# A four-layer conditional residual stack: a new order of the first block's preparation on ACT, VectorE and TensorE

**Profiler page.** The page is one execution under the profiler, slowest core; times in us unless marked ns, Lnnn a source line. Parts: engine busy times, 40 slices in busy tenths (PEclk is TensorE's granted clock), DMA queues, the critical chain, the costliest instruction groups (busy, mean ns, idle before and its releaser), DMA issues.

```text
span 785.9 us, 14375 instructions
## 1 busy us (share of the span) xinstructions
PE 718.9 (91%) x3616; PEld 581.7 (74%) x3617; DVE 494.7 (63%) x910; ACT 301.6 (38%) x553; POOL 349.9 (45%) x486
## 2 busy tenths in 40 slices
PE   1688799999999999999999999999999999999962
PEld 1466687877878787887878787887878787877852
DVE  5567566666666657566666657565666657565553
ACT  4144333333343344334343344334343344333331
POOL 3788884634334153434335153434335153432343
PEclk9989999999999999999999999999999999999986
DMA  7954633525152432525252432526152433423231
GB/s 240 298 150 125 133 82 92 130 64 157 46 143 61 122 96 85 136 58 147 62 142 66 121 97 86 135 58 164 44 140 64 128 89 92 129 54 92 64 91 27
DMA packets 108648, 84.71 MB, mean 108 GB/s; under 512 B 54572, under 2 KB 95544, under 8 KB 108472
## 3 DMA queue, kind: packets, MB, share of 16 engines
q1 hardware_dynamic: 62712, 63.56, 28.9%
q10 hardware_dynamic: 45888, 20.59, 11.0%
HBM read 71.12 MB, written 12.32 MB: 106 GB/s over the span
## 4 chain that ended last, share of the span: by engine, by line
PE 68%; DVE 13%; issue 6%; POOL 4%; ACT 3%; DMA 3%; SPq 2%; ACTq 0%; DVEq 0%; POOLq 0%
PE bank L548 11%; PE bank L549 11%; PE bank L553 11%; PE bank L710 8%; PE bank L635 6%; PE bank L734 4%; PE bank L616 3%; PE bank L742 2%; DVE x L1315 2%; PE bank L691 2%; PE bank L687 2%; PE bank L688 2%; DVE x2p L1320 2%; PE bank L659 2%; PE bank L671 2%
## 5 line engine op out<-in xcount | busy, mean ns | idle before, releaser
L1287 DVE SCALAR_TENSOR_TENSOR hp<-bank,hp 128x512 fp32r<-128x512 f32 x128 | 87.6, 687 | 52.5 <-ACT hp L931 51.8
L931 ACT ACTIVATE hp<-bank 128x512 fp32r<-128x512 f32 x128 | 75.8, 594 | 113.5 <-PE bank L616 86.7
L1665 POOL TENSOR_TENSOR y<-x,adds 128x512 f32<-128x512 f32 x31 | 40.2, 1298 | 145.6 <-DVE x L1342 137.3
L548 PE MATMUL bank<-x1p,w_wi 128*128 128x512 f32 x256 | 103.9, 406 | 0.0
L549 PE MATMUL bank<-x1p,w_wi 128*128 128x512 f32 x256 | 102.1, 399 | 0.0
L553 PE MATMUL bank<-x1p,w_wi 128*128 128x512 f32 x256 | 102.0, 398 | 0.0
L549 PE MATMUL bank<-hp,w_wo 128*128 128x512 f32 x256 | 100.6, 393 | 0.0
L553 PE MATMUL bank<-hp,w_wo 128*128 128x512 f32 x256 | 100.5, 393 | 0.0
L548 PE MATMUL bank<-hp,w_wo 128*128 128x512 f32 x256 | 100.5, 393 | 0.0
L635 PE MATMUL bank<-hp,w_a 128*128 128x512 f32 x252 | 83.5, 412 | 0.8 <-DVE x L1315 0.6
L710 PEld LDWEIGHTS bank<-w_sub,x2p 128*128 128x128 f32 x496 | 65.2, 192 | 17.5 <-issue 15.9
(11 more groups left out here) (237 smaller groups left out, 1434.8 us busy)
## 6 DMA issues: line engine op xcount, KB each, us to landing
adds<-in_prof_adds SPq DMA_DIRECT2D x124, 128.0 KB, 2.9
w_a<-a_tables ACTq DMA_DIRECT2D x30, 320.0 KB, 4.4
w_b<-b_tables ACTq DMA_DIRECT2D x120, 80.0 KB, 2.4
out_rows<-y SPq DMA_DIRECT2D x128, 64.0 KB, 2.0
x_in<-in_x_rows SPq DMA_DIRECT2D x124, 64.0 KB, 1.9
sub_bias<-in_sub_b SPq DMA_DIRECT2D x124, 64.0 KB, 2.7
gains<-in_prof_g SPq DMA_DIRECT2D x124, 64.0 KB, 2.7
y<-in_weights SPq DMA_DIRECT2D x5, 512.0 KB, 4.5
```

Source lines behind the costliest of these rows:

```text
L548: nc.tensor.matmul(bank, w(0), x(0), start=first, stop=False)
L931: nc.scalar.activation(hp[:, m % 2, 0, :], h_bank[m % 2][:, :], ACT.Relu).then_inc(h_hi, 1)
L1287: V.scalar_tensor_tensor(out=hp[:, m % 2, 1, :], in0=h_bank[m % 2][:, :], scalar=0.0, in1=f32(hp[:, m % 2, 0, :]), op0=ALU.max, op1=ALU.su ...
L1665: G.tensor_tensor(y[:, half, :].rearrange("p (t c) -> p t c", c=D), x3v, bases_of[own][:, :, 0:D], ALU.add).then_inc(y_base, 1)
```

**Starting point.**

| what | before |
|---|---|
| median of 3 runs | 786.37 us (785.95 to 788.94) |
| the profiled execution | 787.67 us, span 785.9 us |
| TensorE busy | 718.9 us (91%) |
| VectorE, GpSimd, ACT busy | 494.7, 349.9, 301.6 us |
| TensorE busy, 0 to 20 us and 20 to 35 us | 3.84 and 9.92 us |
| TensorE busy, 35 to 45, 45 to 55, 55 to 65, 65 to 75, 75 to 85 us | 5.64, 10.00, 10.00, 7.58, 6.29 us |
| TensorE busy, 200 to 300 us | 98.13 us |
| granted TensorE clock of the run | 0.98 |

**Task.**

```python
x = x + lora_B[lang] @ (lora_A[lang] @ x) + lang_embed[lang]            # rank 16
h = relu(wi @ x + 2 * common_wi_b @ (common_wi_a @ x) + 2 * experts_wi_b[e] @ (experts_wi_a[e] @ x))
x = x + wo @ h + 2 * common_wo_b @ (common_wo_a @ h) + 2 * experts_wo_b[e] @ (experts_wo_a[e] @ h)   # F = 1024
x = x + weight[e] @ x + bias[e]                                         # 256 x 256 for each expert
z = relu(down_w[p].T @ x + down_b[p])                                   # 128 wide
y = x + up_w[p].T @ z + up_b[p]
x = x + layernorm(y) * ln_g[p] + ln_b[p]
```

**Patch.** The instructions of the first block's preparation are put in another order; none is added or taken away. ACT takes the first common factor, x's upper part and the embeddings' columns ahead of the raw expert tables (`split_hi(2)`) and the other factors, and the copy of the masked first product (`t0`) ahead of the split of chunk 3. VectorE takes x's lower part and the mask of the first product ahead of factors 1 to 3, the lower part of the product ahead of `add_to(3)`, and `add_to(5)` behind the second product. TensorE takes the first product ahead of `common(3)`. GpSimd and the order of the DMA queues' issues on SyncE are as before.

```diff
--- before.py
+++ after.py
@@ -764,9 +764,9 @@
                 counts()
                 listing(1, list_bank[0], FIRST)
                 embeddings(1, t2_bank, FIRST)
+                t0(0, 0)
                 pe.wait_ge(factor_split, 2)
                 common(3)
-                t0(0, 0)
                 x1_cols(0)
                 pe.wait_ge(emb_made, 1)
                 common(5)
@@ -1024,19 +1024,19 @@
                 split_hi(1)
                 act.wait_ge(ids_made, 1)
                 load_x(act, mybir.EngineType.Activation, 0, HR, HR)
+                factor(0, small_landed, 16)
+                x_hi(0, 0)
+                row_columns(1, t2_bank, 0, FIRST)
                 split_hi(2)
-                factor(0, small_landed, 16)
                 factor(1, common_b_landed, 16)
-                row_columns(1, t2_bank, 0, FIRST)
                 factor(2, common_a_landed, 32)
                 factor(3, common_a_landed, 32)
-                x_hi(0, 0)
                 wait_chunk(act, 0)
                 wait_chunk(act, 2)
                 for slot in range(SLOTS):
                     first_a(act, slot_expert(mybir.EngineType.Activation, 0, slot), slot)
+                t0(0)
                 split_hi(3)
-                t0(0)
                 x1_hi_of(0, 0)
                 t1(0)
 
@@ -1433,22 +1433,22 @@
                 make_masks(1, 0, FIRST)
                 split_lo(1)
                 factor(0)
-                factor(1)
-                factor(2)
                 dve.wait_ge(xh_ready, 1)
                 V.tensor_tensor(rows_by_k(x1p[:, 0, 1, :, :]), x_by_k, rows_by_k(f32(x1p[:, 0, 0, :, :])),
                                 ALU.subtract).then_inc(xl_ready, 1)
-                factor(3)
-                add_to(3)
                 dve.wait_ge(masks_made, 1)
                 t0(0)
+                factor(1)
                 t0lo(0)
+                add_to(3)
+                factor(2)
                 x1_sum(0, 0)
                 x1lo(0, 0)
+                factor(3)
                 add_to(4)
-                add_to(5)
                 t1(0)
                 t1lo(0)
+                add_to(5)
 
             def step(n, par, main, tail, front):
                 blk_t, blk_f = n - 1, n + 1
```

**Estimate beforehand.** The prediction took GpSimd's chain as the bound: chunk 3's split 2.5 us later, less 0.75 us of slack, adds 1.8 us where TensorE meets it, while TensorE's 5 us become waiting. Forecast 788.0 us, range 783.0 to 791.0.

**After the run.** The edit hardly moved the run time (+0.33%).

The kernel takes 788.73 us after the change (median of 20 runs, 787.07 to 791.96) against 786.62 us before (median of 20 runs, 783.79 to 788.94). The ratio is 1.0033 with a 95% interval of 1.0021 to 1.0044: about 2.6 us slower (0.0033 x 786.62); the medians themselves differ by 2.1 us. The profiled execution has a span of 789.7 us, and TensorE's, VectorE's, ACT's and GpSimd's busy times are 719.5, 492.7, 301.5 and 352.3 us, within 2.4 us of those before. Nothing is added; the work waits elsewhere.

A forecast was written before the change was run, and what follows sets the result against it.

The forecast's parts named there:

- GpSimd's chain: GpSimd's splits of raw tables and chunk 3, three bins, until its last weight split; predicted to add 1.8 us.
- TensorE's gain: In the front, block 0's hidden matmuls were expected some 5 us earlier on TensorE.
- GpSimd's split of chunk 3 comes 2.5 us later: In block 0's preparation, GpSimd's split of weight chunk 3 was expected at about 28.4 us against 25.88.
- The slack of 0.75 us: GpSimd's wait for ACT before subtracting block 1's x, expected to reduce the 2.5 us lateness to 1.8.
- The front gives TensorE 5 us: Moving the fifth chunk's addition behind the second LoRA product's mask: 4.7 us freed, hidden matmuls some 5 us earlier.
- TensorE's gain turns into waiting for block 1's x: The 5 us TensorE gains in the front were expected to become waiting for GpSimd's block 1 x.
- The meeting point: Where TensorE meets GpSimd's chain, after its last weight split ends at 87.5 us: taken as 102.28 us, 1.8 us later.
- The other side, 782 us: Rival: bins and block 1's splits run faster, 4 us of the front survive; faster by over 0.5% had chance 0.15.

**Why the prediction came out as it did.**

The main cause of the measured loss is GpSimd's chain: the new order makes GpSimd start its split of weight chunk 3 at 28.65 us instead of 25.88, and everything behind that split on GpSimd, up to block 1's x (64.20 us instead of 59.47) and the last weight split (ending at 90.5 instead of 87.5), is late. TensorE meets it where the last product of block 0's second layer waits for its operand t2s: GpSimd's split frees a buffer, the load of the last weight chunk into it goes out at 82.59 us instead of 79.53, ACT copies that chunk ahead of t2s, and the product starts at 88.33 us instead of 85.26. Making GpSimd late by eight instructions whose results nothing uses, in the kernel before and with nothing else moved, gave a ratio of 1.0041 (1.0028 to 1.0054), and filling GpSimd's new waiting time with its first bin in the changed kernel gave 1.0008 (0.9993 to 1.0023); the change itself gave 1.0033 (1.0021 to 1.0044).

**The direction and the size.** The prediction was 788.0 us in a range of 783 to 791, with 0.70 for a difference within 0.5%. Measured were 788.73 us and a ratio of 1.0033. It forecast a loss of 1.8 us at the place where TensorE meets GpSimd's chain; the ratio says about 2.6 us (1.7 to 3.5). The mechanism, GpSimd's chain overriding whatever TensorE does in the front, was the right one; the size was short by 0.8 us, and one step, TensorE's gain, was wrong but did not count.

**GpSimd's split of chunk 3 comes 2.5 us later: right.** The sum was split of the tables, loads, copy of the first product, its lower part, the addition, copy of chunk 3, ending at 28.4 us. The trace has 28.65.

**The slack of 0.75 us takes part of that away: too kind.** The prediction let the three bins behind the split run as fast as before. Before, from the start of chunk 3's split to the start of block 1's x there were 33.6 us (25.88 to 59.47), 0.75 of them waiting; after, 35.6 (28.65 to 64.20), none waiting. The three bins took 9.3, 9.6 and 11.5 us before and 9.6, 11.0 and 12.4 after. VectorE's instructions with two inputs in SBUF now fell beside other GpSimd instructions: a small one (128x8) that takes 0.20 us elsewhere took 1.18 at 31.00 us, beside such an instruction. That this makes up the whole 2.6 us of the bins is not shown. From block 1's x to the end of the last split GpSimd then won 1.7 us back (28.0 before, 26.3 after). The net lateness is 3.1 us where the prediction had 1.8, and TensorE's product that waits for t2s is late by just that.

**The front gives TensorE 5 us: wrong, and without effect.** The prediction expected the hidden matmuls of block 0 some 5 us earlier, because it took the addition to the fifth weight chunk for the only thing between the second LoRA product and its mask and let that product come no later than before. The addition is gone from there, but the product itself came later, at 38.81 us instead of 32.95, for its weights w_a had not landed. Their loads stand on ACT behind GpSimd's split of the tables; they went out at 22.96 us instead of 19.53, and now met the 2.5 MB of table stores issued at 23.91. The prediction counted those 1.83 us of issue as ACT's time and forgot the landing. The first expert matmul came 1.0 us later instead of 5 earlier. It did not matter: in a run of the changed kernel with the stores put behind the landing, that matmul came at 36.51 us, 6.7 us earlier than after the change, and the ratio stayed at 1.0032 (1.0016 to 1.0048).

**TensorE's gain turns into waiting for block 1's x: right, and more clearly so than said.** After the change TensorE waits 4.3 us for that x, with the stores behind the landing 7.5, and with the raw tables expanded first on ACT again, which brought the first expert matmul to 37.40 us and GpSimd's split of chunk 3 to 29.78, it waits 10.7 us and the ratio is 1.0057 (1.0035 to 1.0079). The meeting point was put too late: the prediction took the transposes at 102.28 us, but TensorE meets the chain first at block 1's first product (66.69 us after the change) and then at the product that waits for t2s. At the latter it had waited 3.0 us already before the change, so there was no slack there at all, although the profile names VectorE as what ended that wait.

**The other side, 782 us,** supposed that the bins and block 1's splits run faster because VectorE's work is moved out of their way, and that 4 us of the front are kept. The three bins ran 2.6 us slower in sum, and none of the kernels with an earlier front was faster than the one before.

**What to carry to other kernels.**

Before moving work to the front of the engine that looks busiest, follow each of the other engines to the next place where that engine must wait for it, and note its slack there: here GpSimd had 0.75 us in 60, so a reordering that cost it 2.8 us made the kernel slower whatever TensorE gained. Follow a wait back through the loads: the engine named as ending TensorE's wait for t2s was VectorE, but what was late was a weight chunk's load, which GpSimd had held back. Where one instruction issues a load, ask not only how long the issue holds the engine but what else is in the DMA queues from then until the load has landed. A wait that a reordering opens on the engine that sets the time can be closed by giving it independent work of its own: with GpSimd's first bin put there the ratio came to 1.0008 (0.9993 to 1.0023), without touching the new order.

**What the hardware showed that was not expected.**

The same loads landed very differently a few microseconds later. From the DMA view of the first 60 us (KB each, median us from issue to landing), before:

```profile
w_a<-w_sub ACTq DMA_DIRECT2D x2, 320.0 KB, 4.2
```

and after, where the large store of the tables overlaps them:

```profile
a_tables<-w_sub SPq DMA_DIRECT2D x1, 2048.0 KB, 11.1
...
w_a<-w_sub ACTq DMA_DIRECT2D x2, 320.0 KB, 8.9
```

The slower of the two took 14.7 us. In a run of the changed kernel with the stores held back until both had landed, and the next weight chunk's load ahead of them, the slower took 7.4 us, and the product that needs both started at 31.78 us. The two transfers are on different queues; the Trainium skill (DMA: Bandwidth & Descriptors, Queues, rings and completion order) says that a DMA engine takes turns between queues packet by packet. The late landing does not contradict that; the runs show that it goes with the stores, and not that taking turns accounts for its length.

VectorE and GpSimd hold each other up. After the change, VectorE's split of a weight chunk took 1.21 us at 60.05, and one of the same shape took 3.38 us when it started 0.04 us after GpSimd's lower part of block 1's x, about as long as that one (2.35) and its own time together:

```profile
60.05 1.21 DVE L1277 TENSOR_TENSOR w_sub<-adds,w_sub 128x1024 fp32r<-128x1024 f32 x1
...
64.24 3.38 DVE L1277 TENSOR_TENSOR w_sub<-y,w_sub 128x1024 fp32r<-128x1024 f32 x1
```

The Trainium skill (SBUF — State Buffer, Who interferes with whom) says that a VectorE instruction with two inputs in SBUF contends with a GpSimd instruction that reads SBUF, and calls the port pair that the two share an exclusive lock. The trace agrees, with 3.38 against 1.21 us.

A wait on TensorE cost more here than its length. After the 4.3 us in which it waited for block 1's x, twelve matmuls came 0.43 us apart, where in the kernel before the same ones came 0.23 apart: the lower clock level (1.2 GHz) against the full one (2.4 GHz). A wait of 2.4 us in the kernel before (67.8 to 70.2 us) left the clock at its full level. The rows are 65 to 75 us, before and after; behind the busy times of TensorE, its weight loads, VectorE, ACT and GpSimd stand the mean granted clock (1.00 and 0.66), the DMA share and GB/s:

```profile
65.00:75.00 10.00, 7.58 (x33) 5.63 (x32) 7.53 (x10) 5.50 (x7) 8.71 (x20) 1.00 0.60 179
```

```profile
65.00:75.00 10.00, 8.31 (x26) 6.69 (x27) 7.00 (x6) 1.99 (x3) 9.09 (x15) 0.66 0.44 138
```
